# A selective-scan block: gates by one Silu, a softplus without a branch, and a four-tile ring for the exponentials

## The diff under test

- Both halves of the convolution and of z lie in one tile `xz` of 4 x 512 columns; one Silu on ScalarE writes u and the gate. Before, each was tanh on ScalarE and a fused operation on VectorE.
- z is projected in slots 15 and 16 into pAcc, the experts' accumulator. Before, it was in slots 27 and 28 into bank_x.
- Softplus: with e = exp(-|v|) and l = log(1 + e), the result is relu(v) plus e times (a constant, minus a multiple of l, minus the square of a scaled square of l). It has no comparison; ScalarE and VectorE take both halves in one operation of 1024 columns, and GpSimd's polynomial steps are gone.
- The exponentials go to a ring of four SBUF tiles, `aS`, two slots ahead; TensorE copies dt out three slots ahead. The product with B is written over pU, in the scan's own slot, where before it went to an SBUF tile one slot ahead.
- The first part of the next sequence starts in slot 2 instead of 3; other slots of the table move. The split of half 0 moves from slot 25 to 27, that of half 1 from 28 to 29 (its low parts stay in slot 31).

```diff
+SP_S, SP_C, SP_K, SP_L = 0.036874836084725714, -1.1298120519975388, 2.276475185078262, -0.49999745917974786
...
-        UX_MM, UX_FIN, UY_T, UY_X, UY_DTL, UY_DT, UY_B, UY_C, UY_Z = 0, 9, 10, 11, 13, 14, 16, 17, 18
-        X_FIN = 12
-        X_E = (3, 4, 5, 6, 7, 8, 9, 10, 11)
-        X_D = (4, 6, 6, 8, 8, 9, 10, 11, 12)
-        Y_LN, Y_NORM, Y_XM, Y_T = 12, 13, 14, 15
-        Y_TAP = ((16, 16, 17, 17), (18, 19, 19, 19))
-        Y_SIG, Y_U, Y_XP = (17, 19), (19, 20), 21
-        Y_DT, Y_LG, Y_SP, Y_MIN, Y_SPLIT = (21, 23), (22, 24), (23, 24), (24, 27), (25, 28)
-        Y_B, Y_C, Y_Z, Y_ZS, Y_SZ = 25, 26, (27, 28), (28, 30), (29, 31)
+        UX_MM, UX_FIN, UY_T, UY_XZ, UY_DTL, UY_DT, UY_B, UY_C = 0, 9, 10, 11, 13, 14, 16, 17
+        X_FIN = 11
+        X_E = (2, 3, 4, 5, 6, 7, 8, 9, 10)
+        X_D = (4, 5, 6, 7, 8, 8, 9, 10, 11)
+        Y_LN, Y_NORM, Y_XM, Y_T = 11, 12, 13, 14
+        Y_TAP = ((15, 15, 16, 16), (17, 17, 17, 18))
+        Y_Z, Y_SILU, Y_XP = (15, 16), 18, 20
+        Y_DT, Y_EX, Y_LG, Y_TM, Y_HI = (21, 22), 22, 23, 25, 26
+        Y_DT2, Y_DTU, Y_SPLIT = (25, 25), (26, 28), (27, 29)
+        Y_B, Y_C = 24, 25
 
         W_Y1, W_OUT, W_OT, W_R, W_MS, W_X2 = 2, 3, 4, 5, 5, 6
 
         W_ST, W_NORM, W_T, W_SWT, W_FIN = 8, 8, 9, 14, 31
-        W_E = (19, 20, 22, 23, 24, 25, 26, 27, 28)
-        W_D = (20, 22, 23, 24, 25, 26, 27, 28, 30)
+        W_E = (19, 20, 21, 22, 23, 24, 25, 26, 27)
+        W_D = (21, 22, 23, 24, 25, 26, 27, 28, 29)
 
         G_LN, G_NORM, G_T, G_GATE, G_BIAS, G_SWT = 4, 5, 7, 8, 8, 29
 
         GATE, TOP, TOP_SQRT, TOP_END = 10, 11, 13, 14
 
         Y0_SLOT, SUM_LAG = 19, 5
+        A_PE, A_ACT = 3, 2
...
-            def expert_down(c, m, e):
+            def expert_down(c, m, e, z_before=None):
                 pe.wait_ge(hid_ok[c], m * (E + 1) + e + 1)
+                if c == "w" and e == 0 and z_before is not None:
+                    pe.wait_ge(zc_ok, z_before * HV + HV)
                 last = pe.matmul(pAcc[:], w2T[:, e, :], hid[e % 2][:], start=(e == 0), stop=(e == E))
...
             def replicate_dt(n, k):
                 h, s, q = selected(k)
-                g = n * NT + k
-                if later(g - 1):
-                    pe.wait_ge(h_ok, g - 1)
-                pe.matmul(pA[k % 2][:], rep_sel[:, s, :], stk[0][h][:, q, :], start=True, stop=True).then_inc(dtrep_ok, 1)
-
-            def replicate_dtu(n, k):
-                h, s, q = selected(k)
                 if k % (RG * CG) == 0:
                     pe.wait_ge(stk_ok[h], n * 128 + 128)
                 g = n * NT + k
                 if later(g - 1):
-                    pe.wait_ge(b_ok, g - 1)
+                    pe.wait_ge(dA_ok, g - 1)
+                pe.matmul(pA[k % 2][:], rep_sel[:, s, :], stk[0][h][:, q, :], start=True, stop=True).then_inc(dtrep_ok, 1)
+
+            def replicate_dtu(n, k):
+                h, s, q = selected(k)
+                g = n * NT + k
+                if later(g - 1):
+                    pe.wait_ge(h_ok, g - 1)
                 pe.matmul(pU[k % 2][:], rep_sel[:, s, :], stk[1][h][:, q, :], start=True, stop=True).then_inc(durep_ok, 1)
...
+                    for h in range(HV):
+                        if k == Y_Z[h]:
+                            if h == 0:
+                                pe.wait_ge(xmT_ok, m + 1)
+                            else:
+                                pe.wait_ge(zc_ok, m * HV + h)
+                            pe.matmul(pAcc[:], inzT[:, h * P:(h + 1) * P], xmT[:], start=True, stop=True).then_inc(zfull_ok, 1)
                     if k == Y_XP:
-                        pe.wait_ge(u_ok, m * HV + HV)
-                        project((xc_ok, m * HV + HV), [xpT[:, h, :] for h in range(HV)],
-                                [u_[1 - p][h][:] for h in range(HV)])
+                        pe.wait_ge(xz_ok, m * HV + HV)
+                        project((silu_ok, m + 1), [xpT[:, h, :] for h in range(HV)], [u_[1 - p][h] for h in range(HV)])
...
-                        replicate_dtu(n, 0)
-                        replicate_dtu(n, 1)
-                        replicate_dt(n, 0)
+                        for first_k in range(A_PE):
+                            replicate_dt(n, first_k)
+                            if first_k == 0:
+                                replicate_dtu(n, 0)
                     if k + 1 < NT:
-                        replicate_dt(n, k + 1)
+                        replicate_dtu(n, k + 1)
                     elif more(n):
-                        replicate_dt(n + 1, 0)
-                    if k + 2 < NT:
-                        replicate_dtu(n, k + 2)
+                        replicate_dtu(n + 1, 0)
+                    if k + A_PE < NT:
+                        replicate_dt(n, k + A_PE)
                     elif more(n):
-                        replicate_dtu(n + 1, k + 2 - NT)
+                        replicate_dt(n + 1, k + A_PE - NT)
...
             def dA(n, k):
-                act.wait_ge(dtrep_ok, n * NT + k + 1)
-                act.activation(pA[k % 2][:], pA[k % 2][:], ACT.Exp, scale=a_neg[:, k:k + 1]).then_inc(dA_ok, 1)
+                g = n * NT + k
+                act.wait_ge(dtrep_ok, g + 1)
+                if later(g - 3):
+                    act.wait_ge(h_ok, g - 3)
+                act.activation(aS[k % 4][:], pA[k % 2][:], ACT.Exp, scale=a_neg[:, k:k + 1]).then_inc(dA_ok, 1)
...
-                            act.wait_ge(full["x"], use_x(m, UY_X + h) + 1)
-                            act.activation(xc[h][:], bank["x"][:], ACT.Identity, bias=conv_b[:, h:h + 1], scale=0.5).then_inc(xc_ok, 1)
-                        if k == Y_SIG[h]:
-                            act.wait_ge(xc_ok, m * HV + h + 1)
-                            act.activation(th[h][:], xc[h][:], ACT.Tanh).then_inc(thu_ok, 1)
+                            act.wait_ge(full["x"], use_x(m, UY_XZ + h) + 1)
+                            act.activation(xz[:, h, :], bank["x"][:], ACT.Identity, bias=conv_b[:, h:h + 1]).then_inc(xz_ok, 1)
                     for h in range(HV):
                         if k == Y_Z[h]:
-                            act.wait_ge(full["x"], use_x(m, UY_Z + h) + 1)
-                            act.activation(sz[1 - p][h][:], bank["x"][:], ACT.Copy, scale=0.5).then_inc(z_ok, 1)
-                        if k == Y_ZS[h]:
-                            act.wait_ge(z_ok, m * HV + h + 1)
-                            act.wait_ge(pq_ok, m * HV + HV)
-                            act.activation(th[2 + h][:], sz[1 - p][h][:], ACT.Tanh).then_inc(thz_ok, 1)
+                            act.wait_ge(zfull_ok, m * HV + h + 1)
+                            act.activation(xz[:, HV + h, :], pAcc[:], ACT.Copy).then_inc(zc_ok, 1)
+                    if k == Y_SILU:
+                        act.wait_ge(xz_ok, m * HV + HV)
+                        act.wait_ge(zc_ok, m * HV + HV)
+                        if later(m - 1):
+                            for h in range(HV):
+                                act.wait_ge(yg_ok[h], m - 1)
+                        act.activation(uz[1 - p][:], xz[:], ACT.Silu).then_inc(silu_ok, 1)
+                        act.preload_act_table_set("natural_log_exp_and_others")
...
-                            act.activation(ab[h][:], bank["x"][:], ACT.Abs, bias=dtb[:, h:h + 1]).then_inc(abs_ok, 1)
-                            act.activation(rl[h][:], bank["x"][:], ACT.Relu, bias=dtb[:, h:h + 1]).then_inc(rl_ok, 1)
-                            act.wait_ge(abs_ok, m * HV + h + 1)
-                            act.activation(ab[h][:], ab[h][:], ACT.Exp, scale=-1.0).then_inc(ex1_ok, 1)
-                        if k == Y_LG[h]:
-                            act.wait_ge(ex1_ok, m * HV + h + 1)
-                            act.activation(dt_[h][:], ab[h][:], ACT.Ln, bias=1.0).then_inc(lu_ok, 1)
-
-                            act.activation(th[h][:], ab[h][:], ACT.Square, bias=l1p[:, 0:1]).then_inc(pu_ok, 1)
-                            if later(m):
-                                act.wait_ge(sz_ok, m * HV)
-                            act.activation(th[2 + h][:], ab[h][:], ACT.Identity, bias=l1p[:, 2:3], scale=L1P_1).then_inc(pz_ok, 1)
-                            act.wait_ge(pu_ok, m * HV + h + 1)
-                            act.activation(th[h][:], th[h][:], ACT.Square, bias=l1p[:, 1:2],
-                                           scale=L1P_4 ** 0.5).then_inc(pv_ok, 1)
+                            act.activation(ab[:, h, :], bank["x"][:], ACT.Abs, bias=dtb[:, h:h + 1]).then_inc(ab_ok, 1)
+                            act.activation(rl[:, h, :], bank["x"][:], ACT.Relu, bias=dtb[:, h:h + 1]).then_inc(rl_ok, 1)
+                    if k == Y_EX:
+                        act.wait_ge(ab_ok, m * HV + HV)
+                        act.activation(ab[:], ab[:], ACT.Exp, scale=-1.0).then_inc(ex1_ok, 1)
+                    if k == Y_LG:
+                        act.wait_ge(ex1_ok, m + 1)
```

(135 more changed lines are left out.)

2 lines of the change are left out of this document (removed).

## The program it belongs to

```python
x = x + 0.5 * ffn(layernorm(x))
x = x + mamba(layernorm(x))
x = x + 0.5 * ffn(layernorm(x))

# ffn: two of 8 experts per token by gate logits + bias, weights from sigmoids,
#      each expert w2 @ relu(w1 @ x)**2, and one shared expert (a ninth)
# mamba:
out = rmsnorm(x) * norm_w
x_branch, z_branch = split(out @ in_proj_w.T, 2)          # 256 channels each
x_conv = silu(conv_b + causal_conv4(x_branch))            # this is u
dt_low, B, C = split(x_conv @ x_proj_w.T)                 # 16, 16, 16
dt = softplus(dt_low @ dt_proj_w.T + dt_proj_b)
for t in range(512):                                      # 256 channels x 16 states
    h = exp(dt[t, :, None] * A) * h + (dt[t] * u[t])[:, None] * B[t]
    y[t] = (h * C[t]).sum(-1)
y = (y + u * D) * silu(z_branch)
out = rmsnorm(y @ out_proj_w.T + x) * norm_f_w
```

## The kernel as it stood

| | |
|---|---|
| median of 3 runs | 1004.19 us (998.91 to 1005.73) |
| profiled execution, span | 997.1 us |
| TensorE matmul busy | 748.7 us, 75% |
| VectorE busy | 785.8 us, 79% |
| ScalarE busy | 511.0 us, 51% |
| GpSimd busy | 485.7 us, 49% |
| VectorE busy in the windows 410 to 530 us and 530 to 650 us | 103.9 and 109.3 of 120 us |
| TensorE busy, ScalarE busy, granted clock in 410 to 530 us | 95.7 us, 68.6 us, 0.93 |
| VectorE's comparison `cr<-ab,dt` (L950) | x16, 15.2 us, mean 949 ns |
| the stacks' DMA, from issue to landing | median 2.4 us |

### One profiled run, no edit

How to read it: one execution, slowest core, us unless ns; L and a number is a source line. 1 busy time by engine, 2 the same in 40 slices (tenths; PEclk the granted TensorE clock), 3 DMA queues, 4 the chain that set the end, 5 groups by cost and what they waited for, 6 DMA issues and landing times. The chain is left out here.

```text
span 997.1 us, 9653 instructions
## 1 busy us (share of the span) xinstructions
PE 748.7 (75%) x2336; PEld 320.1 (32%) x2336; DVE 785.8 (79%) x1394; ACT 511.0 (51%) x961; POOL 485.7 (49%) x380
## 2 busy tenths in 40 slices
PE   1565786688698969968698859885997689758827
PEld 1221232234233423323333423332433333223312
DVE  0441787789989997979899997999799988998632
ACT  1226543755287536835386537753684358524312
POOL 0002643783359435944368435943496347745400
PEclk9987596769799979989899979998998989767858
DMA  4200600060204102240206011320214020302001
GB/s 133 96 12 0 169 1 11 0 170 0 77 21 138 43 1 96 51 131 0 96 0 179 1 55 41 117 64 1 85 43 137 0 86 19 76 0 86 12 27 68
DMA packets 32964, 58.39 MB, mean 59 GB/s; under 512 B 6064, under 2 KB 15504, under 8 KB 32912
## 3 DMA queue, kind: packets, MB, share of 16 engines
q1 hardware_dynamic: 31760, 56.15, 19.0%
q10 hardware_dynamic: 1152, 1.70, 0.5%
HBM read 38.70 MB, written 2.36 MB: 41 GB/s over the span
## 5 line engine op out<-in xcount | busy, mean ns | idle before, releaser
L1012 POOL TENSOR_TENSOR pS<-hS,Crep 128x512 f32<-128x512 f32 x256 | 333.9, 1309 | 347.4 <-DVE hS L763 346.6
L763 DVE TENSOR_TENSOR_SCAN hS<-pA,bS 128x512 f32<-128x512 f32 x256 | 309.6, 1210 | 21.4 <-ACT pA L563 20.8
L395 PE MATMUL pA<-stk,rep_sel 128*128 128x512 f32 x256 | 163.5, 640 | 120.3 <-DVE hS L763 120.2
L563 ACT ACTIVATE pA<-pA,a_neg 128x512 f32<-128x512 f32 x256 | 165.9, 651 | 88.7 <-PE pA L395 87.5
L755 DVE TENSOR_TENSOR bS<-pU,Brep 128x512 f32<-128x512 f32 x256 | 172.7, 675 | 25.9 <-PE pU L404 22.1
L599 ACT ACTIVATE hid<-tS 128x512 f32<-128x512 f32 x144 | 90.6, 629 | 138.4 <-DVE tS L872 131.3
L376 PE MATMUL pAcc<-hid,w2T 128*128 128x512 f32 x288 | 146.2, 599 | 1.0 <-ACT hid L599 1.0
L395 PEld LDWEIGHTS pA<-stk,rep_sel 128*128 128x128 f32 x256 | 54.3, 212 | 245.6 <-DVE hS L763 208.2
L404 PE MATMUL pU<-stk,rep_sel 128*128 128x512 f32 x256 | 115.1, 450 | 3.6 <-DMA stk<-lo 3.6
L372 PE MATMUL bank_x<-xnT_x,w1T 128*128 128x512 f32 x144 | 82.5, 656 | 7.4 <-DVE tS L872 6.6
L412 PE MATMUL pY<-pS,sum_sel 128*32 128x512 f32 x512 | 80.6, 706 | 3.5 <-POOL pS L1012 3.5
(11 more groups left out here) (149 smaller groups left out, 958.1 us busy)
## 6 DMA issues: line engine op xcount, KB each, us to landing
wbc<-w_dram_x SPq DMA_DIRECT2D x32, 512.0 KB, 5.5
wbc<-w_dram_w SPq DMA_DIRECT2D x32, 512.0 KB, 5.4
stk<-hi SPq DMA_DIRECT2D x64, 128.0 KB, 2.4
stk<-lo SPq DMA_DIRECT2D x64, 128.0 KB, 2.4
x_in<-in_x SPq DMA_DIRECT2D x8, 256.0 KB, 6.5
out<-x SPq DMA_DIRECT2D x8, 256.0 KB, 3.5
hS<-in_rep_sel ACTq DMA_DIRECT2D x2, 256.0 KB, 7.0
w1T<-in_w1T ACTq DMA_DIRECT2D x2, 256.0 KB, 8.4
```

The source lines that it names most:

```text
L395: pe.matmul(pA[k % 2][:], rep_sel[:, s, :], stk[0][h][:, q, :], start=True, stop=True).then_inc(dtrep_ok, 1)
L563: act.activation(pA[k % 2][:], pA[k % 2][:], ACT.Exp, scale=a_neg[:, k:k + 1]).then_inc(dA_ok, 1)
L763: dve.tensor_tensor_scan(hS[k % 4][:], pA[k % 2][:], bS[k % 4][:], 0.0, ALU.mult, ALU.add).then_inc(h_ok, 1)
L1012: pool.tensor_tensor(pS[k % 8][:], hS[k % 4][:], Crep[p][:], ALU.mult).then_inc(p_ok, 1)
```

## Timing with the edit

Run time went up by 15.1%.

The changed kernel takes 1152.99 us (1152.03 to 1155.37) against 1004.96 us for the kernel before on the same chip: a ratio of 1.151, 95% interval 1.146 to 1.156. The forecast was 984 us, in a range of 952 to 1014. Times are medians of four runs, four to seven for the kernel before, which lie within 1% of each other except for one slow run of 1526 us in experiment 2, which its ratio leaves out.

A forecast was written before the change was run, and what follows sets the result against it. VectorE was taken to bound the kernel. Terms of -46 (operations), -45 (waits), +31 (product to scan), +28 (hand-over) and +16 (waits elsewhere) gave -16 us, perhaps -20 with the cheaper start: about 984 us, range 952 to 1014.

The forecast's parts named there:

- fall by 46 us: VectorE's queue: 79.6 us of minima, gates, products and comparisons removed, 34 us of fused operations added, net 46 us less.
- the 31 us: VectorE, 256 scans: each scan now directly follows the product it reads, adding 0.12 us each, 31 us.
- The two fused operations: VectorE: two replacement operations of 1024 columns, estimated at 2.1 us each, 34 us in all.
- 0.12 was forecast: VectorE, product then dependent scan: 0.12 us extra per scan from the dependence.
- the hand-over: Between sequences: TensorE asks for the stack earlier, its low parts come later; 3 to 5 us stall each, some 28 us.
- its worst case: Late stack delays expert weights, 8 us per sequence, wide operations at 2.8 us: near 1027 us; slower by over 1%, chance 0.17.
- the wait that the ring was said to remove: VectorE: 21 us of scans waiting for exponentials mostly go, within about 45 us of waits saved.
- 16 us of waits: Added to the sum for waits reappearing at unnamed places: 16 us.
- The start was to be cheaper: Start of the kernel: a cheaper start perhaps takes the total saving from 16 to 20 us.
- VectorE sets the pace: Steady stretch: VectorE busy 104 to 109 of every 120 us, so the change is priced on its queue.

The follow-up runs named there:

- experiment 2: The changed kernel with dt copied two slots ahead instead of three, the stack request kept in slot 29 by an explicit wait: 1089.41 us, ratio 1.086.

## Looking back

### Why the prediction was wrong

**The main cause of the measured outcome** is that TensorE's queue got two new places to stand, and each holds up work behind it that VectorE needs. One: the copies of dt run three slots ahead over two PSUM banks, so that TensorE waits for exponentials which ScalarE reaches only after its long operations (TensorE stands 70 us for them; none before). With dt copied two slots ahead instead, and nothing else changed, the kernel took 1089.41 us instead of 1152.99. Two: TensorE asks for the next sequence's stack in slot 29, where it was slot 30, while the stack is made two slots later than before (53 us of standing in seven hand-overs; under 5 before). With the request moved to slot 31 alone it took 1113.06 us. With both, 1052.95 us, which gives back 100 of the 148 us lost; with the stack made one slot earlier on top, 1033.11 us. And the kernel before, given the late split and the early request alone, went from 1004.0 to 1046.16 us.

**What the prediction had right.** VectorE's work shrank. Its operations were forecast to fall by 46 us, and its busy time fell by 40 us; the 31 us put on products followed at once by their scans are gaps and do not count as busy. The two fused operations were put at 2.1 us each and took 1.22 us. The scans' wait for exponentials went from 20.8 to 1.9 us. A product and the scan behind it now start 0.78 us apart, 0.60 before, when the scan did not read that product: 0.18 us more, where 0.12 was forecast. And the hand-over was named as the place of a new stall.

**Step that failed first: the hand-over, mis-sized.** The prediction put the new stall between two sequences at 3 to 5 us each, 28 us in all, and at 8 us each in its worst case. Slots 30 and 31 took 10.8 us a sequence more than before, and in the hand-over from 604 to 619 us VectorE idled 11.15 us. The duration of the stacking was right: it was put at about 6 us from the first low part to the last issue, which took 5.7 us, and at 2.4 to land. What was left out is what happens after the stack has landed. From the copy that waited to the operand that VectorE was waiting for, TensorE had 6.4 us of matmuls in its queue, at a granted clock of 0.55 after 7.5 us of standing. The stall is the stand plus the backlog, less what VectorE still had to do (7.5 + 6.4 - 3.2 us, and 0.5 until the operand is there), not the stand alone less that lead. The Trainium skill (TensorE: Matmul & The Clock Gate, Step-by-step: what each phase is for) says that matmuls stay in program order and only weight loads are pulled ahead. The trace agrees: the copy of dt\*u for slot 31 read a stack that was long there, and started only at 618.36 us, 6.4 us after the copy that had waited.

**Step that failed worst: the wait that the ring was said to remove.** The prediction counted the ring of four tiles for the exponentials as pure gain (45 us with the other waits of VectorE) because exponentials may run two slots ahead. The scans' own wait did go, but VectorE's idle time over the span grew from 211 to 405 us. The prediction did not ask who is tied to ScalarE in return. Before, a copy of dt waited for a scan, and for ScalarE only through that scan. Now copy k+3 waits for exponential k+1, and that stands behind whatever ScalarE does in the slots between: a Silu with two table loads (4.5 us), a softplus chain of four wide operations. The wait moved from the scan to TensorE and took the experts' matmuls along. The sum had no term for it, only 16 us of waits "that turn up elsewhere"; copying dt two slots ahead instead of three gave back 63.6 us. The start was to be cheaper, too, by some 4 us; the first scan came 7.7 us later.

**The premise: VectorE sets the pace.** It held for the kernel before (104 to 109 of 120 us busy). In the same windows of the changed kernel VectorE is busy 76 and 84 of 120 us, so pricing every edit on VectorE's queue could not find a loss on TensorE's. In slots 21 to 25 (575 to 590 us) TensorE is the busy one. The columns are busy time of PE, PEld, DVE, ACT and POOL, then granted clock and DMA:

```profile
410.00:530.00 120.00, 91.59 (x269) 38.45 (x269) 76.08 (x115) 54.90 (x98) 48.45 (x40) 0.84 0.20 58
530.00:650.00 120.00, 87.91 (x251) 35.73 (x251) 83.70 (x138) 54.50 (x98) 50.42 (x42) 0.84 0.19 57
575.00:590.00 15.00, 14.40 (x40) 5.25 (x38) 10.63 (x13) 11.08 (x16) 5.09 (x4) 1.00 0.00 0
```

**What stays open.** With the two requests mended and the stack a slot earlier, 29 us over the kernel before remain. Counted from scan to scan, the first scan comes 6.5 us later, and a sequence takes 3.5 us more (2.7 us of it in slots 0 to 13). The 0.18 us between product and scan would make 2.5 us of those 2.7 in 14 slots, but the run meant to show it (product a slot ahead, 1094.22 us) also moved the request for the stack to slot 30, and can't tell. How much the earlier start of the x side or the new place of z cost was not tried by itself. Nor is it shown how much of the loss is the standing as such and how much the lower granted clock that comes with it: TensorE was busy 59 us longer with the same matmuls.

### What to carry to other kernels

Issuing further ahead is only free if the buffer for it is free as early: an in-order queue that asks for something sooner also stands sooner, with all its later work behind it. For each wait that a change adds or moves, write down what lies behind it in the same queue and who needs that; the price is the stand plus the backlog, less the work that the waiting engine still has. A view that lists the idle time before weight loads and before matmuls shows one stand twice; take the stands from the timeline. Time from scan to scan by slot, against the same list of the kernel before, shows such places, where shares of busy time only say that every engine got idler.

### What was not expected of the hardware

- A stand of TensorE is paid for again in clock. The granted clock was 0.72 in the 7 us of the stand and 0.55 in the 7 us of backlog after it; two expert matmuls took 2.08 us there, and 1.02 us at a granted clock of 1.00. Over the run the granted clock was 0.828, against 0.875 before and 0.869 in the best of the mended kernels. After the 4.46 us stand behind the Silu it was 0.58 for 3 us, and two expert matmuls took 1.91 us.
- Operations of 1024 columns of float32 from SBUF to SBUF took 1.22 us on VectorE, close to the mean of one of the 512-column fused operations that they replace (949 to 1363 ns). GpSimd stood idle during the wide ones in the sequence shown, and was at work throughout a gate operation of 1.41 us at 536.12 us in the kernel before; that this is the reason is not shown.
